# The identity loaded first, the last group normalised ahead of the modulation sums, and seven more zero matmuls

**Profiler page.** One profiled execution on the slowest core, in us unless ns is written; L12 is line 12 of the kernel. 1 busy time (PEld: TensorE's weight loads), 2 busy tenths in 40 slices (PEclk: granted clock), 3 DMA queues, 4 the chain that ended last, 5 costly groups with the idle time before them and its releaser, 6 DMA issues.

```text
span 79.0 us, 1366 instructions; the slowest of 8 cores (77.0 to 79.0 us)
## 1 busy us (share of the span) xinstructions
PE 68.9 (87%) x482; PEld 53.9 (68%) x482; DVE 53.5 (68%) x158; ACT 33.4 (42%) x63; POOL 42.0 (53%) x56
## 2 busy tenths in 40 slices
PE   3991199699999999999999999999999969899910
PEld 1330198578898788538867699779889937598700
DVE  1073401797753985999996639999997296889540
ACT  0615070989699999502332634000310335352200
POOL 2013524079839559489600699369999983400000
PEclk9999975559999999999999999999999999999999
DMA  0978999998731000000000000000000000000061
GB/s 10 193 154 247 236 263 344 309 292 268 155 74 26 4 0 0 0 4 0 8 0 0 0 0 0 0 8 0 0 0 4 0 0 0 0 0 8 15 220 35
DMA packets 5274, 5.69 MB, mean 72 GB/s; under 512 B 1161, under 2 KB 4370, under 8 KB 5266
## 3 DMA queue, kind: packets, MB, share of 16 engines
q1 hardware_dynamic: 4306, 4.54, 20.5%
q10 hardware_dynamic: 960, 1.05, 4.8%
HBM read 5.06 MB, written 0.52 MB: 71 GB/s over the span
## 4 chain that ended last, share of the span: by engine, by line
PE 30%; DVE 20%; POOL 18%; DMA 10%; issue 9%; ACT 6%; SPq 1%; POOLq 1%; DVEq 0%; ACTq 0%
POOL prod L364 11%; DMA circ_sb<-in_circ 10%; DVE prod L655 9%; PE pA L909 9%; PE pQ L909 4%; PE pS L850 3%; POOL xs L342 3%; ACT hT_hi L434 3%; PE pQ L1052 2%; PE pS L948 2%; PE pQ L1065 2%; POOL prod L372 2%; DVE xhat L575 2%; ACT keys_back L414 2%; PE pA L874 2%
## 5 line engine op out<-in xcount | busy, mean ns | idle before, releaser
L364 POOL TENSOR_TENSOR prod<-probs,vals 128x512 f32<-128x512 f32 x8 | 8.8, 1121 | 7.2 <-DVE probs L683 7.2
L697 DVE TENSOR_TENSOR prod<-pS,vals 128x512 f32<-128x512 f32 x15 | 9.1, 682 | 0.0
L357 POOL TENSOR_TENSOR prod<-queriesT,keys_back 128x512 f32<-128x512 f32 (+1 forms) x6 | 7.1, 1198 | 3.0 <-ACT keys_back L414 3.0
L655 DVE TENSOR_TENSOR prod<-pQ,keys_own 128x512 f32<-128x512 f32 x14 | 8.5, 681 | 0.0
L1009 PE MATMUL pQ<-circ_sb,prod 128*128 128x128 f32 x66 | 8.1, 275 | 0.0
L567 DVE BATCH_NORM_STATS2 bn<-xs 128x6 f32<-128x256 f32 x12 | 4.3, 415 | 5.4 <-DMA xs<-in_x 5.4
L312 POOL TENSOR_TENSOR vareps<-mv,lnc 128x2 f32<-128x2 f32 (+2 forms) x7 | 1.5, 209 | 11.7 <-DVE mv L570 11.7
L1009 PEld LDWEIGHTS pQ<-circ_sb,prod 128*128 128x128 f32 x66 | 7.4, 142 | 0.4 <-DVE prod L697 0.2
L357 POOL TENSOR_TENSOR prod<-queriesT,keys_own 128x512 f32<-128x512 f32 (+1 forms) x5 | 5.8, 1179 | 1.7 <-ACT queriesT L414 1.7
L599 DVE TENSOR_TENSOR hT_lo<-pA,hT_hi 128x512 fp32r<-128x512 f32 x6 | 4.1, 692 | 3.5 <-ACT pA L440 3.4
L487 ACT ACTIVATE attnT<-pQ,bqkv_sb 128x256 f32<-128x256 f32 (+1 forms) x4 | 1.5, 417 | 11.6 <-PE pQ L1009 11.6
(11 more groups left out here) (145 smaller groups left out, 170.8 us busy)
## 6 DMA issues: line engine op xcount, KB each, us to landing
xs<-in_x SPq DMA_DIRECT2D x2, 512.0 KB, 12.1
wmodT_sb<-in_wmodT SPq DMA_DIRECT2D x1, 1024.0 KB, 14.6
xs<-in_x SPq DMA_DIRECT2D x2, 256.0 KB, 4.8
wmod_sb<-in_wmod ACTq DMA_DIRECT2D x1, 512.0 KB, 7.5
wqkv_sb<-in_wqkv ACTq DMA_DIRECT2D x2, 256.0 KB, 10.5
wqkv_sb<-in_wqkv SPq DMA_DIRECT2D x1, 256.0 KB, 11.8
wproj_sb<-in_wproj SPq DMA_DIRECT2D x1, 256.0 KB
wbase_sb<-in_wbase SPq DMA_DIRECT2D x1, 256.0 KB
```

Of the source, the lines that this page charges most:

```text
L357: ins = g_.tensor_tensor(dst[:, :, a:b], queriesT[:, :, h * PW + a:h * PW + b], keys, ALU.mult)
L364: g_.tensor_tensor(prod[h][k][:, :].rearrange("p (a d) -> p a d", d=DH), probs[h][:, k, :].unsqueeze(2).broadcast_to([P, PH, DH]), values_ ...
L655: v.tensor_tensor(prod[h][k][:, :].rearrange("p (a t) -> p a t", a=HALVES), pQ[:, :, h * PW:(h + 1) * PW], keys, ALU.mult).then_inc(qkv_do ...
L697: v.tensor_tensor(prod[h][k][:, :].rearrange("p (a d) -> p a d", d=DH), pr.unsqueeze(2).broadcast_to([P, PH, DH]), values_at(h, k), ALU.mult)\
```

**Starting point.**

- median of 3 runs: 82.43 us
- profiled execution: 80.9 us, span of its slowest core (3) 79.0 us
- spans of the 8 cores: 77.0 to 79.0 us, granted clock 0.955 to 0.977
- busy share of core 3: PE 87%, DVE 68%, ACT 42%, POOL 53%
- zero matmuls of the front: end at 6.17 us
- first `xhat` pair ready: 7.87 us
- first `hT_hi` starts: 13.65 us
- four 128x512 products from 18.13 us: 1.07 us
- ScalarE's idle time ahead of keys_own / queriesT: 0.20 / 0.49 us
- granted clock, 11 to 17 us: 0.50; 1.00 from 18 us on

**Computes.**

```python
mod = (silu(c) @ wmod).reshape(2, 6, 1, -1)
sa, ca, ga, sb, cb, gb = (mod[:, i] for i in range(6))   # ga, gb: at least 0.25 in size
h = layernorm(x) * (1 + ca) + sa
q, k, v = split(h @ W_qkv + b_qkv)            # 16 heads of 16
attn = softmax(where(mask, q @ k.T * 16 ** -0.5, -inf)) @ v
x = x + ga * (attn @ W_proj + b_proj)
h = layernorm(x) * (1 + cb) + sb
x = x + gb * (h @ base_W.T + base_b + shared_lora(h) + top2_of_6_routed_loras(h))
```

**Modification.** The load of the identity is issued ahead of the two loads of the core's own x. Sixteen warm-up matmuls become 17, and three zero matmuls follow each of the two halves of the group-2 transposes. VectorE normalises the last group (slots 3, group 0) before the modulation sums, and all eight sums stand ahead of `hT_rest(1)`.

```diff
-WARM = 16
-HOLD = 6
+WARM = 17
...
+            sp.dma_start(circ_sb[:, 0:P], circ[:, 0:P]).then_inc(ld_ident, 16)
             load_x(0)
             load_x(1)
-            sp.dma_start(circ_sb[:, 0:P], circ[:, 0:P]).then_inc(ld_ident, 16)
...
             stats_slots(3)
-            modulation_sums(0, 3)
             normalise_slots(3)
+            modulation_sums(0, MC)
             hT_rest(1)
-            modulation_sums(3, MC)
             qk_products(0, 0, 2)
...
-            def hold_clock():
+            def hold_clock(dst, n):
 
-                for _ in range(HOLD):
-                    t_.matmul(pA[3][:, :], warm_sb[:, 0:P], warm_sb[:, :], start=True, stop=True)
+                for _ in range(n):
+                    t_.matmul(dst[:, :], warm_sb[:, 0:P], warm_sb[:, :], start=True, stop=True)
...
             own_transposes(0)
+            hold_clock(pS[1], 3)
             shift_scale()
             own_transposes(1)
+            hold_clock(pS[1], 3)
             project_high("K", 2)
...
-            hold_clock()
+            hold_clock(pA[3], 6)
```

**Forecast.** The prediction took the chain through VectorE's hT_lo of group 1 to bound the kernel, the front's gain being used up in waiting for it: 82.43 + 0.3 = about 82.7 us, range 81.4 to 83.7.

**Effect.** The edit cost 3.2% of the run time.

The changed kernel takes 84.76 us (median of 9 runs, 84.22 to 85.42) against 82.32 us of the kernel before (10 runs). The ratio is 1.0318, 95% interval 1.0279 to 1.0356: slower by 3.2%, some 2.6 us. In the profiled execution the spans of the cores are 77.1 to 82.9 us (before 77.0 to 79.0). Every ratio here compares undisturbed executions alone, so it need not be the quotient of the two medians beside it.

What follows compares the result with a forecast made beforehand.

Steps and rivals of the forecast that it cites:

- the change takes this wait away; the first xhat is ready at 7.87 us: TensorE's front: the 3.51 us wait for the identity goes; transposes, shift-scale products and zero matmuls move some 2 us forward.
- The clock probably stays high: TensorE's front: granted clock, before 0.50 from 11 to 17 us, stays up as idle shrinks from 3.5 to about 1.7 us.
- The same bytes lie ahead of the group-1 load: VectorE's group-1 statistics still wait for their x load until 14.20 us, so little of the front's gain survives.
- The reordering on VectorE: VectorE before hT_lo of group 1: eight sums end near 25.56 us, delaying it 0.55 us; 0.2 to 0.5 us arrive.
- The way to slower that the prediction named: TensorE's new waits between 15.5 and 19 us drop clock from 22 to 30 us: about 2.5 us, 85 us; slower 0.09.

**Why the prediction was wrong.**

**The main cause: the first x load became late, so TensorE started later and stayed longer at its low clock.** The identity's load was put ahead of x. It was issued at 0.74 us, x at 1.17 instead of 0.74 us, and x then landed at 5.4 to 8.3 us instead of 3.9 to 5.2. With this part alone the kernel took 85.36 us, 1.047 of the time before (1.038 to 1.057); the changed kernel with the identity alone put back took 0.986 (0.974 to 0.998). Both ways round it costs 4.6 to 4.7%, about 3.8 us; the rest of the change gives 1.4% (0.2 to 2.6) back, which leaves the measured 3.2%. How much of the 3.8 us is the late x itself and how much the clock, no run separates.

**The step that failed: "the change takes this wait away; the first xhat is ready at 7.87 us".** TensorE's wait of 3.51 us for the identity was read rightly, but it was not removed. The first xhat pair was ready at 11.91 us on the slowest core, and the wait became one of 4.81 us for xhat, at the end of the chain x, statistics, rstd, xhat, whose start was taken over from the old trace as if it didn't depend on what was issued before it. xhat was only about 1.8 us ahead of the identity (7.87 against 9.68), so this is all that an early identity could give there; on two of the eight cores TensorE already waited for xhat, and it could give nothing. With the identity's load moved alone, x was issued 0.43 us later and landed 2.8 us later in the median core. The same rows that price a load's wait don't say what an earlier issue of it does to its neighbours.

**"The clock probably stays high" failed with it.** The empty stretch was to shrink from 3.5 to 1.7 us. It grew to 4.7 to 5.0 us on the four slowest cores, and the clock stood at its 1.2 GHz level from about the first transposes on: for some 10.3 us on the slowest core against 6.8 before (an estimate from the mean clocks, 0.938 of 82.9 us and 0.957 of 79.0). The shift-scale products took 3.41 us instead of 2.85. What that level costs is seen on two cores of the changed kernel with equal x and equal transposes at 9.61 us: clock 1.000 and 77.1 us on one, 0.936 and 80.6 us on the other. On both TensorE had been empty for less than 2 us; so a short gap did not guarantee the clock, it only left it open.

**"The same bytes lie ahead of the group-1 load" was right and beside the point.** It was the term that was to hold the front in place: group 1's statistics waiting for their load until 14.2 us. In the changed kernel they no longer wait for it on seven of the eight cores; they stand behind modT in VectorE's list, and modT waits for TensorE. The bound changed sides, from a load to the slow TensorE, and the 4.2 us that TensorE had lost by the first hT_hi reached the last hT_lo in full.

**The sum of the slowest cores.** Before (core 3) and after (core 5): first transposes 9.68 and 12.05 us (+2.4, x late); three zero matmuls at half clock behind them (+1.3, on the chain that ended last from 12.71 to 13.99); shift-scale products at half clock throughout (+0.6); that is hT_hi at 13.65 and 17.82 us (+4.2). At hT_lo of groups 1 and 0 it is +4.8, the second three zero matmuls among it. The span grows by 3.9 only, as the tail is 0.9 us shorter. The zero matmuls are on this path, but they don't explain the loss: with x early all seven alone cost 0.7% (0.0 to 1.3%), and with x late and none of them the kernel was slower still, 1.047 against 1.032.

**The reordering on VectorE: predicted to cost 0.2 to 0.5 us, measured -1.0% (-2.2 to +0.1%).** The mechanism exists: with the new order alone the sums pushed hT_lo back by 0.9 us on the core where GpSimd's rstd came latest (normalisation from 21.17 us) and by 0.7 us on the one where hT_hi came earliest (20.29 us). It was plain on two of eight cores only: on seven the normalisation started at 19.0 to 20.3 us and not at 21.46, the time taken from one core. What wasn't foreseen is the last store: the wait for it is 1.5 us with the new order and 2.3 before, which by its size makes up the gain.

**The way to slower that the prediction named** (clock falling later, in the busy stretch, 85 us) came near the measured 84.76 us by luck: the loss came by another path. Something like it did happen on one core of the changed kernel, later than foretold: TensorE, early there, was busy 0.20 of the 2 us before 26 us, and then worked four us at a mean clock of 0.57. That core ended at 79.4 us and didn't set the time.

**Left open.** Why 0.43 us of issue become 2.8 us. A load of only 3 KB in front of x does the same as 64 KB (7.1 us in the median core). Holding the other queue's 512 KB back brings 1.5 us of it back, and issuing that load level with x, nothing in front, makes x late by 2 us on half of the cores. So the start ahead of the other queue is a part of it, as far as one execution shows. The Trainium skill, DMA: Bandwidth & Descriptors, section on queues, rings and completion order, says that each DMA engine goes round the queues that have work for it, packet by packet. By that rule x loses time to the other queue once both are filled, and this is the direction that the runs show. But sharing isn't all: between 2 and 5 us the four cores of the changed kernel with x at 7.8 us or later moved 67 to 83 GB/s, its four others 144 to 203, and the eight of the kernel before 146 to 222. The DMA engines were not idle on those four: their busy share was 0.67 to 0.79, against 0.77 to 1.04 in the kernel before. So they were mostly at work and moved few bytes; why was not isolated. The many small rows of either load in front remain a rival of the 0.43 us.

**What to carry to other kernels.**

The load that starts the longest chain stays first in its queue: here one small load ahead of it cost 4.7%, about 3.8 us, for a wait of which at most 1.8 us could have been saved. A large load of another queue issued level with it can make it late too (by 2 us on four of eight cores). Before a wait is priced as removable, ask what the waiting engine would wait for next and whether that thing's time survives the move. Zero matmuls meant to hold TensorE's clock cost least where it is still high (0.81 us for three) and nearly twice that where it has already fallen (1.5 us).

**What the runs showed that was not expected.**

- The last store. After 45 us of identical work, the wait for it is 2.2 to 3.1 us on the cores of the six kernels with VectorE's old order and 1.4 to 2.0 us on those of the three with all eight sums behind the last normalisation. They also differ in a queue that brings instructions (q14): 4 packets on every core of the six, 3 within the span on every core of the three, whose fourth comes after the end. That the packet delays the store is an inference from this coincidence; no run isolates it.
- With the other queue's 512 KB load issued level with it, the first x load landed at one of two levels, 4.0 to 4.5 or 6.2 to 6.5 us, in the one execution of that kernel. With a load in front of x there was a spread, 5.8 to 8.1 us.
- The granted clock reads 1.00 from the first us on, but in the changed kernel's warm-up on core 5 the weight loads follow one another every 0.43 us until 5.4 us, and the last five take 0.96 us together. So the figure does not tell the speed of the first us, and the mean clocks of cores are to be compared with one another only.
- Adding seven zero matmuls left three of eight cores at a mean clock of 1.000, where the profiled execution before had none, and the ratio was still 1.007. One reason stands in VectorE's and GpSimd's rows, here of core 3 of that kernel, whose clock was 1.000:

```profile
20.27 4.30 DVE L574 TENSOR_SCALAR xhat<-xs,mv,rstd 128x256 f32<-128x256 f32 x4
```

```profile
20.23 3.87 POOL L356 TENSOR_TENSOR prod<-queriesT,keys_own 128x512 f32<-128x512 f32 x3 [0.82 <-ACT queriesT L413]
```

With a faster front the queries are ready earlier, GpSimd starts its score products earlier, and they fall on VectorE's last normalisation. That then takes 2.4 to 4.4 us instead of 1.38, and hT_lo of group 1 comes behind it. This is so on five of the eight cores with the zero matmuls alone, and on ten of the 72 cores of all nine kernels; on the 62 others GpSimd's products started at least 1.04 us after the normalisation, which took 1.38 or 1.39 us. The two slowest cores of the kernel with the zero matmuls alone (80.2 and 80.0 us) are among the five, and on both the clock fell again after 26 us. With VectorE's new order added, the normalisation no longer waits for three sums: it took 2.4 us on three cores and 1.38 on five. That the one engine's work slows the other's is read from these rows; no run isolates it.
